# A two-layer decoder on one core: setup loads and a rotation table moved into later stages

**Profiler page.** One profiled execution on the slowest core, in us unless ns is written; L12 is line 12 of the kernel. 1 busy time (PEld: TensorE's weight loads), 2 busy tenths in 40 slices (PEclk: granted clock), 3 DMA queues, 4 the chain that ended last, 5 costly groups with the idle time before them and its releaser, 6 DMA issues. The chain is left out here.

```text
span 1482.6 us, 43681 instructions
## 1 busy us (share of the span) xinstructions
PE 1203.2 (81%) x15334; PEld 942.4 (64%) x15334; DVE 1147.9 (77%) x3000; ACT 681.3 (46%) x1602; POOL 672.5 (45%) x914
## 2 busy tenths in 40 slices
PE   0799999997995759689999999679999999514756
PEld 0577777776884747567777777467777777412323
DVE  4688888865997985567787787668888888696987
ACT  0355555553442112144454445346666666335833
POOL 2577777754223750311111110087777787341027
PEclk9999999999997559799999999889999999856977
DMA  8997000001110125300000000000000000100002
GB/s 298 368 344 233 0 0 0 2 2 30 43 39 22 65 86 172 97 13 14 14 14 11 14 8 2 12 15 16 11 14 14 14 15 9 49 12 0 1 15 100
DMA packets 80782, 81.07 MB, mean 55 GB/s; under 512 B 5616, under 2 KB 77040, under 8 KB 80368
## 3 DMA queue, kind: packets, MB, share of 16 engines
q1 hardware_dynamic: 70704, 65.75, 13.6%
q0 software_dynamic: 3072, 8.39, 1.8%
q10 hardware_dynamic: 6912, 5.71, 1.2%
HBM read 31.87 MB, written 47.97 MB: 54 GB/s over the span
## 5 line engine op out<-in xcount | busy, mean ns | idle before, releaser
L769 POOL TENSOR_TENSOR l1x_rms<-l1x_mean_sq,minus_half 128x32 f32<-128x32 f32 x32 | 175.2, 5474 | 8.8 <-DVE l1x_mean_sq L574 5.6
L730 POOL DMA_INDIRECT l1a_row_in<-rows_out,slots x32 | 32.4, 1013 | 261.6 <-DVE x_all L529 193.2
L490 DVE TENSOR_REDUCE l0a_neg_max<-l0a_scores 128x4 f32<-128x512 f32 x128 | 79.5, 684 | 21.8 <-PE l0a_scores L363 21.8
L762 POOL TENSOR_SCALAR_AFFINE_SELECT l0a_probs_t<-l0a_probs_t 128x512 f32<-128x512 f32 x128 | 95.0, 742 | 0.0
L753 POOL TENSOR_TENSOR l0a_by_sin<-l0a_qk,tables 128x256 f32<-128x256 f32 x64 | 57.2, 914 | 77.3 <-DVE l0a_qk L565 77.3
L490 DVE TENSOR_REDUCE l1x_neg_max<-l1x_scores 128x4 f32<-128x512 f32 x128 | 82.2, 684 | 5.1 <-PE l1x_scores L351 4.9
L490 DVE TENSOR_REDUCE l1a_neg_max<-l1a_scores 128x4 f32<-128x512 f32 x128 | 79.5, 683 | 6.8 <-PE l1a_scores L363 6.7
L505 DVE TENSOR_TENSOR l1a_probs_t<-l1a_probs_t,tables 128x512 f32<-128x512 f32 x128 | 82.1, 683 | 2.4 <-ACT l1a_probs_t L646 2.4
L1797 POOL TENSOR_TENSOR x_all<-x_all,l1f_addend 128x256 f32<-128x256 f32 (+1 forms) x32 | 36.1, 1150 | 101.9 <-DVE l1f_addend L1761 101.5
L646 ACT ACTIVATE l0a_probs_t<-l0a_scores 128x512 f32<-128x512 f32 x128 | 69.8, 613 | 21.0 <-PE l0a_scores L391 21.0
L646 ACT ACTIVATE l1a_probs_t<-l1a_scores 128x512 f32<-128x512 f32 x128 | 66.1, 603 | 21.6 <-PE l1a_scores L391 21.6
(11 more groups left out here) (391 smaller groups left out, 3904.9 us busy)
## 6 DMA issues: line engine op xcount, KB each, us to landing
rows_in<-zeros SPq DMA_DIRECT2D x16, 2048.0 KB, 17.4
l0f_xn<-rows_in SPq DMA_DIRECT2D x39, 128.0 KB, 2.1
rows_out<-l0f_y ACTq DMA_DIRECT2D x39, 128.0 KB, 1.8
l0x_c_t<-in_ctx_t SPq DMA_DIRECT2D x32, 128.0 KB, 2.1
l1x_c_t<-in_ctx_t SPq DMA_DIRECT2D x32, 128.0 KB, 2.1
out<-x_all SPq DMA_DIRECT2D x8, 512.0 KB, 2.9
x_all<-in_x SPq DMA_DIRECT2D x1, 3584.0 KB, 13.0
L_experts_sb<-in_L_experts SPq DMA_DIRECT2D x1, 2048.0 KB, 10.5
```

Of the source, the lines that this page charges most:

```text
L490: dve.tensor_reduce(neg_max[:, g, :], score_banks[g][:].rearrange("p (j s) -> p j s", j=4), axis=AX.X, op=ALU.max, negate=True).then_inc(m ...
L730: pool.indirect_dma_start(row_in[:, b % 4, :], None, rows_out, bass.IndirectOffsetOnAxis(ap=slots[:, b:b + 1], axis=0)).then_inc(row_loade ...
L762: pool.affine_select(probs_t[:, g, :, :], probs_t[:, g, :, :], [[0, 4], [1, S]], ALU.is_ge, 0.0, base=0, channel_multiplier=-1).then_inc(z ...
L769: pool.tensor_tensor(rms[:], mean_sq[:], k.minus_half[:, 0:2 * H], ALU.pow).then_inc(rms_done, 1)
```

**Old kernel.**

| | us |
|---|---|
| median of 3 runs | 1490.9 (1490.67 to 1493.69) |
| the profiled execution | 1484.38 |
| its span | 1482.6 |
| PE busy | 1203.2 (81% of the span) |
| VectorE busy | 1147.9 (77%) |
| ScalarE busy | 681.3 (46%) |
| GpSimd busy | 672.5 (45%) |
| median from issue to landing, the 3584 KB load of `x` | 13.0 |
| median from issue to landing, the 2048 KB load of the experts | 10.5 |

**Task.**

```python
x = x + L0_attn(layernorm(x), ...)          # 16 heads, causal, rotation by place in the sequence
x = x + L0_xattn(layernorm(x), ctx, ctx)    # one head, keys and values from ctx
x = x + L0_ffn(layernorm(x), ...)           # router, best of 8 experts
x = x + L1_attn(layernorm(x), ...)          # 16 heads, window of 64
x = x + L1_xattn(layernorm(x), ctx, pos, pos, ...)   # 16 heads, rotation by given positions
x = x + L1_ffn(layernorm(x), ...)           # quantised feed-forward

# in L1_xattn, for q and k of each head (HD = 16):
inv_freq = 10000 ** (-arange(0, 16, 2) / 16)
ang = pos[:, None, :, None] * inv_freq      # pos: (32, 128), up to 2047.4
cos, sin = cos(ang), sin(ang)
x1, x2 = split(rms_norm(q_or_k) * w, 2)
rotated = concat([x1 * cos - x2 * sin, x1 * sin + x2 * cos])
```

**Modification.** The setup block keeps the loads that the first attention needs; the load of sequences 4 to 31 of `x` and of the nine later weights is issued by SyncE at the start of `l0a` (`fetch`). The table `l1_rope` is made in three pieces: angles on GpSimd at the end of `l0x`, two sines on ScalarE at the start of `l0f`, and the products with the norm weights on GpSimd at the end of `l1a`. The table's own eight parts serve as scratch. In `l0f` ScalarE converts the experts' bias after the router's sequences instead of before them, and GpSimd starts the split of `L1_xattn_w_in` after six tiles instead of after the places are known.

```diff
@@ heads_attention, SyncE
                 clear_former(sp, k)
+                if fetch is not None:
+                    fetch(sp)
                 if fill is not None:
...
@@ experts, ScalarE
-            act.wait_ge(bias_loaded, 16)
-            act.activation(bias_parts[:], bias_rows[:], ACT.Copy).then_inc(bias_high_done, 1)
+            if act_first is not None:
+                act_first(act)
             for b in range(B):
...
                                xn_bank[:, 0:D], ACT.Copy).then_inc(xn_t_done, 1)
+            act.wait_ge(bias_loaded, 16)
+            act.activation(bias_parts[:], bias_rows[:], ACT.Copy).then_inc(bias_high_done, 1)
             act.wait_ge(shifted_done, 1)
...
@@ experts, GpSimd
-            pool.wait_ge(places_done, 1)
+            pool.wait_ge(high_done, 6)
             if pool_after is not None:
                 pool_after(pool)
@@ decoder
+            rope_parts = [l1_rope[:, :, i * HD // 2:(i + 1) * HD // 2] for i in range(8)]
...
+            def step(eng, instruction):
+                chained[0] += 1
+                instruction.then_inc(rope_chain, 1)
+                eng.wait_ge(rope_chain, chained[0])
+
+            def rope_angles(pool):
+                sine, cosine, turns, part = (rope_parts[i] for i in (7, 3, 0, 1))
+                step(pool, pool.tensor_tensor(sine, pos[:, :, None].broadcast_to([P, B, HD // 2]),
+                                              table["freq"][:, None, :].broadcast_to([P, B, HD // 2]),
+                                              ALU.mult))
+                step(pool, pool.tensor_scalar(turns, sine, 1.0 / TWO_PI, ROUND, ALU.mult, ALU.add))
+                step(pool, pool.tensor_scalar(turns, turns, -ROUND, None, ALU.add))
+                for part_of in PI_PARTS:
+                    step(pool, pool.tensor_scalar(part, turns, -part_of, None, ALU.mult))
+                    step(pool, pool.tensor_tensor(sine, sine, part, ALU.add))
+                step(pool, pool.tensor_scalar(sine, sine, -PI_BELOW, PI_BELOW, ALU.max, ALU.min))
+                step(pool, pool.tensor_scalar(cosine, sine, float(np.pi / 2), None, ALU.add))
+                step(pool, pool.tensor_scalar(turns, cosine, 1.0 / TWO_PI, ROUND, ALU.mult, ALU.add))
+                step(pool, pool.tensor_scalar(turns, turns, -ROUND, -TWO_PI, ALU.add, ALU.mult))
+                step(pool, pool.tensor_tensor(cosine, cosine, turns, ALU.add))
+                step(pool, pool.tensor_scalar(cosine, cosine, -PI_BELOW, PI_BELOW, ALU.max, ALU.min))
+
+            def rope_waves(act):
+                act.wait_ge(rope_chain, 15)
+                for part in (rope_parts[7], rope_parts[3]):
+                    act.activation(part, part, ACT.Sin).then_inc(sines_done, 1)
+
+            def rope_table(pool):
+                half = HD // 2
+                pool.wait_ge(sines_done, 2)
+                step(pool, pool.tensor_scalar(rope_parts[6], rope_parts[7], -1.0, None, ALU.mult))
+                step(pool, pool.tensor_scalar(norm_w[:, 1, :], norm_w[:, 1, :], HD ** 0.5, None, ALU.mult))
+                for to, source in ((0, 3), (1, 3), (2, 3), (3, 3), (4, 6), (5, 7), (6, 6), (7, 7)):
+                    which, f = to % 4 // 2, (to if to < 4 else 1 - to) % 2
+                    w = norm_w[:, which, f * half:(f + 1) * half]
+                    step(pool, pool.tensor_tensor(rope_parts[to], rope_parts[source],
+                                                  w[:, None, :].broadcast_to([P, B, half]), ALU.mult))
+
+            def late_loads(sp):
+                sp.dma_start(x[:, 4:B, :], a["x"][4:B].rearrange("b t d -> t b d")
+                             ).then_inc(x_loaded[1], 16)
+                for n in list(weights)[2:]:
+                    src = a[n].rearrange("(c p) n -> p c n", p=P)
+                    sp.dma_start(weights[n][:], src).then_inc(loaded[n][0], 16)
...
@@ setup block, SyncE
-                    for s in (row_loads[-1], small[-1]):
-                        sp.wait_ge(s, 16)
-                    sp.dma_start(x[:, 4:B, :], a["x"][4:B].rearrange("b t d -> t b d")
-                                 ).then_inc(x_loaded[1], 16)
-                    for n in list(weights)[2:]:
-                        src = a[n].rearrange("(c p) n -> p c n", p=P)
-                        sp.dma_start(weights[n][:], src).then_inc(loaded[n][0], 16)
+                    n = "L0_attn_w_out"
+                    sp.dma_start(weights[n][:], a[n].rearrange("(c p) n -> p c n", p=P)
+                                 ).then_inc(loaded[n][0], 16)
@@ setup block, ScalarE and VectorE: the two sines and all steps of the table are gone
-                    for s in small[0:5]:
+                    for s in small[0:2]:
                         dve.wait_ge(s, 16)
...
-                    for s in small[5:] + row_loads:
+                    for s in small[2:] + row_loads:
                         dve.wait_ge(s, 16)
-                    dve.tensor_tensor(fold.products[:], l0_xattn_bq[:], l0_xattn_bk[:], ALU.mult)
...
+                    dve.tensor_tensor(fold.products[:], l0_xattn_bq[:], l0_xattn_bk[:], ALU.mult
+                                      ).then_inc(k.constants_done, 1)
@@ the stages
+                            fetch=late_loads,
                             pool_after=lambda pool: halve(pool, "L0_experts", [0]))
+            def halve_and_angles(pool):
+                halve(pool, "L0_experts", [1])
+                rope_angles(pool)
...
-                              pool_after=lambda pool: halve(pool, "L0_experts", [1]))
+                              pool_after=halve_and_angles)
...
-                    pool_after=lambda pool: halve(pool, "L1_xattn_w_in", range(KC)))
+                    pool_after=lambda pool: halve(pool, "L1_xattn_w_in", range(KC)), act_first=rope_waves)
...
-                            scale=HD ** -0.5, loads=[loaded["L1_attn_w_in"], loaded["L1_attn_w_out"]])
+                            scale=HD ** -0.5, loads=[loaded["L1_attn_w_in"], loaded["L1_attn_w_out"]],
+                            pool_after=rope_table)
```

More of the change, by code:

```diff
@@ L143, in heads_attention @@
                     loads=(), x_arrives={}, pool_after=None, fold=None, fill=None,
-                    gathered=None):
+                    gathered=None, fetch=None):
     XN, PR, QK, SC, PV = 1, 2, 3, 4, 5
@@ L1012, in experts @@
 def experts(nc, name, x, k, w_router, router_bias, w_experts, expert_bias, rows_in, rows_out,
-            zero_filled, scattered, y_stored, slots, gates, loads, pool_after=None):
+            zero_filled, scattered, y_stored, slots, gates, loads, pool_after=None, act_first=None):
     with ExitStack() as ctx:
@@ L1913, in halve @@
                                        ).then_inc(halved[n], 1)
+            pos = big("pos", [P, B])
+            norm_w = big("norm_w", [P, 2, HD])
+            rope_chain, sines_done = sem("rope_chain"), sem("sines_done")
+            rope_parts = [l1_rope[:, :, i * HD // 2:(i + 1) * HD // 2] for i in range(8)]
+            chained = [0]
+            def step(eng, instruction):
+                chained[0] += 1
+                instruction.then_inc(rope_chain, 1)
+                eng.wait_ge(rope_chain, chained[0])
@@ L1915, in decoder @@
+            def late_loads(sp):
[4 more added lines that the diff above has]
+                    sp.dma_start(weights[n][:], src).then_inc(loaded[n][0], 16)
             with ExitStack() as part:
                 scale = sb("l0_scale", [P, 1], F32, part)
-                pos = sb("pos", [P, B], F32, part)
@@ L1918, in decoder @@
[L1918 to L1923, removed]
                 small = [sem(f"small{i}") for i in range(9)]
-                sin_angle, cos_angle, sin_done, chain = map(sem, ("sin_angle", "cos_angle",
-                                                                   "sin_done", "setup_chain"))
@@ L1930, in spread @@
                     return row.rearrange("(a n) -> a n", a=1).broadcast_to([P, width])
-                smalls = [(tables[:], a["tables"]), (pos[:], a["pos_t"]),
-                          (scale[:], spread(a["L0_scale"], 1)),
+                smalls = [(tables[:], a["tables"]), (scale[:], spread(a["L0_scale"], 1)),
+                          (l0_xattn_bq[:], a["L0_xattn_bq"]),
+                          (l0_xattn_bk[:], a["L0_xattn_bk"]),
+                          (pos[:], a["pos_t"]),
                           (norm_w[:, 0, :], spread(a["L1_q_norm"], HD)),
@@ L1936, in decoder @@
                           (clips[:, 0:1], spread(a["clip_x"], 1)),
-                          (clips[:, 1:2], spread(a["clip_down"], 1)),
-                          (l0_xattn_bq[:], a["L0_xattn_bq"]),
-                          (l0_xattn_bk[:], a["L0_xattn_bk"])]
+                          (clips[:, 1:2], spread(a["clip_down"], 1))]
                 row_loads = [sem(f"row{i}") for i in range(4)]
@@ L1943, in _ @@
                 def _(sp):
-                    for n in ("L0_attn_w_in", "L0_attn_w_out"):
```

(12 more changed lines are left out.)

**Outcome.** Faster: a run takes 1.5% less time than it did.

The changed kernel took 1469.93 us (median; 1469.41 to 1471.05) against 1491.76 us (1490.67 to 1493.69) for the kernel before: ratio 0.9853, 95% interval 0.9836 to 0.9870. That is 21.8 us less; the forecast was 1476.5 us. The traced execution of the change took 1471.05 us. Executions of the kernel before lie anywhere from 1484.0 to 1494.6 us, most of the longer ones with a lower mean granted clock (0.907 to 0.909 instead of 0.910 to 0.916), and both its traces are of shorter ones, so that the traces of the two kernels differ by less than their medians.

The account below looks back on a forecast made before the run. The prediction took SyncE's queue of load issues to bound the kernel where the change acts first, the setup. Sum: 1490.9 - 13.1 - 4.2 - 1.5 + 3 + 1.5 = 1476.6 us; predicted 1476.5 us, range 1470 to 1484.

Parts of the forecast that it names:

- step 1: Setup: moving SyncE's late load issues into the first attention starts that attention about 13.1 us earlier, with no stall expected there.
- The bias conversion ahead of the router costs 4.2 us: Start of experts' stage: ScalarE converts the bias until 473.20 us, transpose there at 468.83; bias last saves 4.2 us.
- The split beside VectorE's steps costs 1.5 us net: Later weight split, away from VectorE's 3.79 us bias subtraction: 2 us allowed, part paid again among tiles; 1.5 us in sum.
- The angles cost 3 us at the end of the second stage: Second stage's end: fifteen GpSimd angle steps pass its end by about 1 us and meet VectorE's chain; put at 3 us.
- the 10 us of the estimate: Fifteen GpSimd angle steps after the split ending at 455.70 us: 0.56 us each plus hand-over, some 10 us.
- The products cost 1.5 us: End of the second self-attention: the ten table steps added on GpSimd cost 1.5 us.

**Why the direction and most terms were right, and the size was not.**

The forecast was 14.4 us less, from 1490.9 to 1476.5 us; the measured change was 21.8 us less, and 1469.93 us lies just below the range's end of 1470. Main cause of the gain: the setup ended when SyncE had issued the last of nine weight loads, long after everything that the first attention needs was there. With these issues put back into the setup, and all else of the change kept, the kernel took 13.3 us more (1483.29 against 1470.0 us), and VectorE stood idle at the end of the setup for 13.16 us. About 7 us of this gain come only because the rotation table left the setup too (step 1).

1. *The setup shortens by 13.1 us, and the first attention does not pay for the moved issues.* Right: 12.8 us in the traces, 13.3 us timed. The later part of `x` landed 9.7 us ahead of its first reader (28.1 and 37.84 us). SyncE's long issue moved along with the others (6.67 us at 15.23 us), and nothing waited for it. But the moved issues, which the forecast named as the only cause, do not earn this alone. In the kernel before VectorE was at the rotation table until 21.16 us, as this row of its timeline shows:

```profile
20.74 0.42 DVE L2031 TENSOR_TENSOR l_rope<-sine,norm_w 128x256 f32<-128x256 f32 x1
```

The last issue ended at 26.98 us. With the issues moved and the table left in the setup, the setup would thus have ended about 5.8 us earlier (an estimate from these two rows; that kernel was not run). The other 7 us need the table moved as well.

2. *The bias conversion ahead of the router costs 4.2 us.* The mechanism was right: the copy of the first transpose moved from behind the bias to right behind PE, and the router's part shrank from 62.7 to 58.3 us, by 4.4 us, in the traces. The two sines put in its place were done at 459.79 us, before the transpose at 461.41 us. With the bias alone put first again the kernel took 7.05 us more, by the medians of four and five executions. The trace of that kernel finds 4.4 us in the stage and under 2 us in unchanged code behind it; the rest is not located, so it is not shown that the term itself was too small.

3. *The split beside VectorE's steps costs 1.5 us net.* This is the step of the sum that failed outright. With the split alone put back right after the places, the kernel took 3.45 us more, and the stretch from the places to the first tile was 8.9 us instead of 5.1, a cost of 3.8 us. I had looked at one row, the bias subtraction (3.79 us beside the split, 2.28 us without). Three of the steps ahead of it were slowed too: they took 0.81, 1.22 and 1.08 us, against 0.17, 0.19 and 0.42 us alone. I had also charged the tiles for the moved split, and they paid nothing: their subtraction stayed at 0.42 us beside a split of 1.82 us. What differs between the two places is that the tiles' VectorE steps read one of their tensors, or the only one, from PSUM, while the bias subtraction and the three slowed steps read two from SBUF. The Trainium skill says in SBUF — State Buffer, section "SBUF: two separate sides", that a VectorE instruction with two SBUF inputs and a GpSimd instruction that reads SBUF exclude each other for a whole instruction. By that the tiles' steps pass freely and the bias subtraction does not, and this case's traces agree with both (0.42 us, and 3.79 against 2.28 us). No run changed only where a step reads from, so this reason is argued and not shown.

4. *The angles cost 3 us at the end of the second stage.* Right: the boundary grew by 3.2 us. The fifteen steps took 12.4 us (444.89 to 457.29 us), more than the 10 us of the estimate, so GpSimd ended 2.3 us after VectorE and held up the next stage by that; VectorE's own chain lost under 1 us beside it. The forecast had it the other way round, about 1 us past VectorE's end and the rest in VectorE's chain, so the match of the sum is partly luck.

5. *The products cost 1.5 us.* GpSimd did the ten steps from 887.9 to 896.5 us, some 40 us ahead of the end of its stage, and the stretch from that stage's start to the next was only 0.3 us longer than before. The fifth stage, however, which merely reads the table, was 2.9 us longer than in the kernel before: 337.7 against 334.8 us. Both traces of before have 334.8 us, and all five traces with the table pieces have 337.1 to 338.8 us; the kernel without the table has 335.8 us. In the stretch 28 to 36 us behind this stage's start the granted clock is 0.50 to 0.64 in those five traces and 1.00 in the three others, and a batch of 32 score matmuls there takes 2.09 us in the change and 1.17 us without the table. So a second stretch near the lower clock goes with the pieces; how they bring it about was not shown. In these stretches of the traces the pieces cost 3.2 and 2 to 3 us, more than the 4.5 us of the forecast. But the whole trace without the table is only 3.5 us shorter, and timed it is 2.3 us, with intervals that overlap, so what the pieces cost in all is not settled.

Three parts undone one by one and the table left out give 13.3 + 7.05 + 3.45 - 2.3 = 21.5 us, the timed gain on that chip (1491.5 to 1470.0 us). By these times the miss of about 7 us is 2.9 us from the bias, 2 us from the split, 2.2 us from the table and 0.2 us from the setup. Each of the four rests on four to six executions of the run, which lie 2.0 to 5.3 us apart, so a sum that fits to a tenth is partly luck. Only the split's share is borne out by the traces; the 5 us put down to the bias and the table are not, and their cause stays open. In the traces, though, the two kernels differ by only 15.6 us. Both traces of the kernel before are of its shorter executions (1484.38 and 1486.63 us of 1484.0 to 1494.6), so what fills its longer ones was never seen, and whether the change removes it stays open.

**To carry to other kernels.**

Look at which queue ends a setup block: issues of loads that nobody needs yet hold up every engine at the block's end, and moving them to the start of the next stage can cost nothing. Then see what would end the block next: here VectorE's table would have kept about 7 of the 13 us. When a GpSimd job runs beside VectorE, add up all VectorE rows in the stretch against the same rows elsewhere, not the one longest; then move it beside steps that read PSUM, which here stayed at 0.42 us. A job put into an engine's idle time at the end of a stage is free only while it ends before the engine that closes the stage.

**What was not expected of the hardware.**

GpSimd's steps with constants took different times on one shape. These are all such steps of the angles and the first step of the products, in the changed kernel's view of the table's tile (durations in ns: shortest, median, longest, then first and last start):

```profile
L1940 POOL TENSOR_SCALAR l_rope<-l_rope x3: 847/848/852, 447.1 to 450.6; 128x256 f32<-128x256 f32 x3
...
L1937 POOL TENSOR_SCALAR l_rope<-l_rope x1: 454/454/454, 445.6 to 445.6; 128x256 f32<-128x256 f32 x1
L1938 POOL TENSOR_SCALAR l_rope<-l_rope x1: 882/882/882, 446.1 to 446.1; 128x256 f32<-128x256 f32 x1
L1942 POOL TENSOR_SCALAR l_rope<-l_rope x1: 1076/1076/1076, 452.3 to 452.3; 128x256 f32<-128x256 f32 x1
L1943 POOL TENSOR_SCALAR l_rope<-l_rope x1: 856/856/856, 453.5 to 453.5; 128x256 f32<-128x256 f32 x1
L1944 POOL TENSOR_SCALAR l_rope<-l_rope x1: 406/406/406, 454.4 to 454.4; 128x256 f32<-128x256 f32 x1
L1945 POOL TENSOR_SCALAR l_rope<-l_rope x1: 404/404/404, 454.9 to 454.9; 128x256 f32<-128x256 f32 x1
...
L1947 POOL TENSOR_SCALAR l_rope<-l_rope x1: 1070/1070/1070, 456.2 to 456.2; 128x256 f32<-128x256 f32 x1
L1959 POOL TENSOR_SCALAR l_rope<-l_rope x1: 882/882/882, 887.9 to 887.9; 128x256 f32<-128x256 f32 x1
```

Steps with two operations of multiply and add (L1937, L1944, L1945) took 0.40 to 0.45 us; steps with a single operation (L1938, L1940, L1943, L1959) took 0.85 to 0.88 us, and the clips of maximum and minimum (L1942, L1947) 1.07 us. The second trace of the change has the same numbers within 5 ns. Five of the fifteen angle steps have a single operation; that a second, neutral one would make them as short as the others was not tried.
